# First attention: the rests of the queries as halves of 256 columns in four units of a head

## The diff under test

`rest_q` gets a parameter that names the halves of a sequence's 512 columns that a call takes, one instruction of 256 columns for each. Within a head, VectorE makes the first half of sequence 0 in unit 2 and its second half in unit 4, the first half of sequence 1 in unit 5 and its second half in unit 6. `qlo_done` is counted up by the second half of each sequence alone. The two calls ahead of the first head take both halves.

```diff
-            def rest_q(h, q, b):
+            def rest_q(h, q, b, halves=(0, 1)):
 
                 dve.wait_ge(q_done, 2 * h + b + 1)
-                sl = slice(b * S, (b + 1) * S)
-                dve.scalar_tensor_tensor(r(qlo[q][:, sl]), bank[2 if b else 0][:, :], DH ** -0.5, rounded(qT[q][:, sl]),
-                                         ALU.mult, ALU.subtract).then_inc(qlo_done, 1)
+                for i in halves:
+                    sl = slice(b * S + i * (S // 2), b * S + (i + 1) * (S // 2))
+                    ins = dve.scalar_tensor_tensor(r(qlo[q][:, sl]), bank[2 if b else 0][:, i * (S // 2):(i + 1) * (S // 2)], DH ** -0.5, rounded(qT[q][:, sl]),
+                                                   ALU.mult, ALU.subtract)
+                    if i:
+                        ins.then_inc(qlo_done, 1)
...
-                    if n in (2, 5) and not last:
-                        rest_q(h + 1, 1 - q, n // 5)
+                    if n in (2, 4, 5, 6) and not last:
+                        rest_q(h + 1, 1 - q, n // 5, (0 if n in (2, 5) else 1,))
```

## The program it belongs to

```python
b, s, _ = x.shape                # 2, 512, 256
qkv = jnp.einsum('bsh,hf->bsf', x, w_qkv).reshape(b, s, 3, N_HEADS, D_HEAD)
...
scores = jnp.einsum('bhqd,bhkd->bhqk', q, k) / jnp.sqrt(jnp.float32(D_HEAD))
probs = jax.nn.softmax(scores, axis=-1)
values = jnp.einsum('bhqk,bhkd->bhkd', probs, v)      # column sums of probs times v
...
out = jnp.einsum('bsf,fh->bsh', values, w_o)
```

## Where the time went without the edit

| what | value |
|---|---|
| time, median of 3 runs | 828.08 us (826.2 to 829.36) |
| the profiled execution's own time | 828.02 us |
| its span | 826.2 us |
| PE busy | 811.3 us (98%) |
| PEld busy | 695.6 us (84%) |
| DVE busy | 627.5 us (76%) |
| ACT busy | 498.0 us (60%) |
| POOL busy | 477.1 us (58%) |
| in the window 140 to 160 us: PE, DVE, ACT, POOL busy | 20.00, 19.07, 15.84, 14.82 us |
| mean granted clock of TensorE | 0.997 of full speed |

### Its profile

The page is one execution under the profiler, slowest core; times in us unless marked ns, Lnnn a source line. Parts: engine busy times, 40 slices in busy tenths (PEclk is TensorE's granted clock), DMA queues, the critical chain, the costliest instruction groups (busy, mean ns, idle before and its releaser), DMA issues.

```text
span 826.2 us, 15580 instructions
## 1 busy us (share of the span) xinstructions
PE 811.3 (98%) x5310; PEld 695.6 (84%) x5310; DVE 627.5 (76%) x1275; ACT 498.0 (60%) x983; POOL 477.1 (58%) x327
## 2 busy tenths in 40 slices
PE   8999999999989999999999999999999999999998
PEld 7888888888857889999999888888898988876687
DVE  6899999999978675775766878687676785437767
ACT  3787877778774575766753475643443535367743
POOL 6577777787674857577575021029947317617820
PEclk9999999999999999999999999999999999999999
DMA  8222222222114376667124050021120010030001
GB/s 347 66 58 77 57 74 51 71 57 77 38 26 177 145 260 175 199 187 194 59 56 122 10 217 1 1 64 40 38 63 18 10 65 1 19 135 3 3 2 52
DMA packets 43506, 68.51 MB, mean 83 GB/s; under 512 B 26112, under 2 KB 29952, under 8 KB 40384
## 3 DMA queue, kind: packets, MB, share of 16 engines
q1 hardware_dynamic: 41920, 63.66, 25.2%
q0 software_dynamic: 1536, 4.20, 1.6%
HBM read 48.44 MB, written 8.39 MB: 69 GB/s over the span
## 4 chain that ended last, share of the span: by engine, by line
PE 83%; DVE 6%; POOL 5%; ACT 2%; issue 2%; DMA 1%; SPq 0%; POOLq 0%; ACTq 0%; DVEq 0%
PE banks L102 25%; PE banks L103 25%; PE banks L104 25%; PE banks L1407 3%; POOL slots L823 2%; POOL arenaC L922 1%; PE banks L1393 1%; PE banks L1023 1%; PE banks L1013 1%; DVE x L1477 1%; DVE arenaB L1925 1%; PE banks L935 1%; POOL arenaB L922 1%; DMA arenaC<-in_wqkv 1%; DVE stats L1482 1%
## 5 line engine op out<-in xcount | busy, mean ns | idle before, releaser
L2189 ACT ACTIVATE banks<-banks,small 128x512 f32<-128x512 f32 x128 | 84.7, 662 | 47.9 <-DVE small L1542 47.8
L104 PE MATMUL banks<-arenaC_rounded,arenaD_rounded 128*128 128x512 f32 (+1 forms) x256 | 89.5, 350 | 0.0
L102 PE MATMUL banks<-xnT_rounded,arenaD_rounded 128*128 128x512 f32 x224 | 87.7, 391 | 0.8 <-POOL arenaC_rounded L788 0.5
L103 PE MATMUL banks<-s_tok_rounded,arenaD_rounded 128*128 128x512 f32 x224 | 87.2, 389 | 0.0
L1542 DVE TENSOR_REDUCE small<-banks 128x1 f32<-128x512 f32 x128 | 86.5, 676 | 0.8 <-PE banks L104 0.8
L104 PE MATMUL banks<-xnT_rounded,arenaD_rounded 128*128 128x512 f32 x192 | 74.8, 389 | 0.0
L104 PE MATMUL banks<-xnT_rounded,arenaC_rounded 128*128 128x512 f32 x192 | 74.7, 389 | 0.0
L102 PE MATMUL banks<-arenaC_rounded 128*128 128x512 f32 (+1 forms) x192 | 71.3, 371 | 0.0
L1564 DVE SCALAR_TENSOR_TENSOR arenaC<-banks,small,arenaC 128x512 f32<-128x512 f32 x96 | 71.2, 741 | 0.0
L103 PE MATMUL banks<-arenaD_rounded,arenaC_rounded 128*128 128x512 f32 (+1 forms) x192 | 68.1, 355 | 0.0
L761 POOL TENSOR_TENSOR arenaD_rounded<-arenaD,arenaC_rounded 128x512 fp32r<-128x512 f32 x32 | 41.4, 1294 | 35.7 <-ACT arenaD L2176 35.7
(11 more groups left out here) (443 smaller groups left out, 2685.1 us busy)
## 6 DMA issues: line engine op xcount, KB each, us to landing
arenaD<-in_wexp SPq DMA_DIRECT2D x8, 1060.0 KB, 5.6
arenaD<-in_wexp SPq DMA_DIRECT2D x8, 1024.0 KB, 5.0
arenaC<-in_wqkv SPq DMA_DIRECT2D x16, 384.0 KB, 3.1
arenaD<-in_wexp SPq DMA_DIRECT2D x8, 512.0 KB, 3.5
g_tok<-arenaC SPq DMA_DIRECT2D x30, 128.0 KB, 2.3
folds<-arenaC SPq DMA_DIRECT2D x30, 128.0 KB, 2.3
slots<-arenaB SPq DMA_DIRECT2D x1, 2560.0 KB, 9.9
arenaC<-slots SPq DMA_DIRECT2D x32, 80.0 KB, 5.0
```

Source lines behind the costliest of these rows:

```text
L102: pe.matmul(o, r(lhs[0]), r(rhs[0]), start=start, stop=False)
L103: pe.matmul(o, r(lhs[0]), r(rhs[1]), start=False, stop=False)
L104: return pe.matmul(o, r(lhs[1]), r(rhs[0]), start=False, stop=stop)
L2189: act.activation(prob[r], prob[r], ACT.Exp, bias=negmax[:, r:r + 1], accum_out=rowsum[:, r:r + 1]).then_inc(exp_done, 1)
```

## Expected

The prediction took TensorE as the limit, barely, at 14.03 us a head against VectorE's 14.12. Waits of +1.0 us and -1.2 us off the end summed to -0.2 us, giving 827.8 us, range 825.3 to 830.8.

## On the chip

The kernel now needs 2.1% more time.

| | before | after |
|---|---|---|
| time, median | 827.96 us | 844.84 us (844.71 to 846.1, 4 runs) |
| ratio | 1 | 1.0207, 95% interval 1.0188 to 1.0225 |
| span of the profiled execution | 826.2 us | 843.0 us |

What follows compares the result with a forecast made beforehand.

Steps and rivals of the forecast that it cites:

- now ends a unit later: Sequence 1's second-half rest in a head: ends about 12.7 us after score 0; the waiting product wants to start at 12.70.
- waits of up to 0.1 us a head: TensorE's product waiting for the late rest: 0.3 us in the first head, up to 0.1 later, together about 1 us.
- the rival's 833: Strongest slower case: late rest holds TensorE 0.4 us in each of 15 heads, 6 us less 1.2; chance of slower 0.13.
- the cost of a half: VectorE's rest instructions: two halves at 0.33 us each, 0.13 us of work more per head.
- VectorE catching up: Halves in units 4 and 6 fill idle time, so VectorE's head shrinks from 14.12 to some 13.75 us.
- 1.2 us off the end of the stage: Head 14's keys and all behind them come about 1.2 us earlier, since unit 5 lags less; this leads into the last head.
- filling VectorE's idle time: Units without a rest or values leave VectorE idle 0.2 us before the reciprocal; 0.33 in units 4 and 6 fills idle time.

## Review

### Why the prediction was wrong

**What was measured and what caused it.** The change made the kernel slower by 2.1%, 844.84 us after 827.96. The main cause: it moves the second half of sequence 0's rest from unit 2 to the end of unit 4 of a head, and `qlo_done`, the counter on which TensorE waits, is counted up for sequence 0 by that half alone. TensorE's projection tile 3, in unit 5, writes the bank that this half reads, and waits for it. In each of 15 heads it starts 1.06 us late and its first products run slower, so that a head takes 15.25 us in place of 14.05: 18.0 us in all. Moved back to unit 2 with the other half, the rest let the kernel take 834.17 us; moved 0.66 us earlier within unit 4, it let TensorE's idle fall by 0.66 us, from 0.90 to 0.24 a head, and the time to 834.99 us. With sequence 1's rest put back instead, 846.01 us were left.

**The step that failed: a wait left out of the sum.** The prediction treated the change as one late rest, that of sequence 1, which "now ends a unit later", and compared it with the tile that waits for it. The diff moves two second halves. That of sequence 0 moves by two units, and the tile that waits for it comes one unit later on TensorE. It was never compared, though the trace of the kernel before has the numbers: sequence 0's rest ended 1.30 us ahead of tile 3, while the accumulation of unit 4 started at 226.93 in that head and leaves VectorE free 0.66 us later, 1.85 us after tile 3 had started at 225.74. In the changed kernel the second half starts 3.57 us behind the first. Counted from the product of score 0 at 127.33 in the changed kernel, the half ends at 136.72, 9.39 us after, and tile 3 wants to start 8.39 us after, 37 products of 0.227. That difference of 1.00 us, with 0.06 us for the signal, is the late start. It does not fade from head to head, because VectorE can't start a head before score 0 is there and then works at its own pace up to unit 4: the row maximum at 128.21 waited for TensorE.

**Tile 5, which the prediction did price.** This is the tile that waits for sequence 1's rest. The prediction forecast waits of up to 0.1 us a head and named 0.4 us a head, 833 us, as the way to a slower kernel. With tile 3's wait taken away by the return of sequence 0's rest to unit 2, tile 5 did hold TensorE, and a head took 14.52 us, 0.47 more than needed. The mechanism was right and its size was missed by a factor of five; the 834.17 us of this kernel are near the rival's 833. The rest ends 12.98 us behind score 0 there (121.30 after 108.32), not 12.7, and a wait costs more than its idle, since the first products behind it follow after 0.33 and 0.24 us in place of 0.227. In the changed kernel itself it costs nothing, as tile 3's wait stands ahead of it in the same head and gives VectorE the time.

**VectorE's load: the cost of a half was right.** It was estimated at 0.33 us; in the changed kernel the next instruction starts 0.33 us behind one. The Trainium skill (Vector Engine (DVE) Microarchitecture Reference, Measured stream behaviour on trn2) gives 1.04 ns per column and about 75 ns per instruction, an estimate of 0.34 us for 256 columns, and the trace agrees. The division alone, with both halves in units 2 and 5, took 830.67 us against 827.72 of the kernel before beside it, ratio 1.0024 (1.0005 to 1.0042); there VectorE's head grew from 14.12 to 14.25 us, by the 0.13 forecast, and TensorE's from 14.05 to 14.25 once VectorE lagged so far that tile 5 waited. VectorE's busy total in the changed kernel rose by 4.9 us, more than the 2.2 us of 32 x 0.07; what makes up the rest is open.

**VectorE catching up, and the end: right in kind.** The prediction expected 1.2 us off the end of the stage, because the last head starts with less lag. In the changed kernel TensorE's wait of 1.3 us ahead of the logits' rows is indeed gone, but there VectorE catches up mostly because TensorE stands still, and 1.3 us are small beside 18.0: 18.0 - 1.3 = 16.7 us, against 16.87 measured at the end of the stage. The catching up alone shows where TensorE does not wait, with both second halves moved to earlier places in units 4 and 6: the wait ahead of the logits' rows fell from 1.26 to 0.40 us, and the column sum just ahead of the last head came 1.64 us late (231.46 in place of 229.82), and the end of the stage only 0.69 us late. So 0.95 us came back, not 1.2.

**It was the place, not the halves.** With the same halves in the same four units, but sequence 0's second half first in unit 4 and sequence 1's ahead of the accumulation in unit 6, the kernel took 828.61 us, ratio 1.0007 (0.9991 to 1.0022): the whole loss is gone. Nothing was gained either: heads of 14.16 us cost 1.64 us, and the end gave 0.95 back. TensorE has 14.05 us of products per head and no idle in this stage before the change, so filling VectorE's idle time had nothing to shorten there.

### What to carry to other kernels

List every signal whose last increment the diff moves, and for each one the consumer; compare the new end with the consumer's wanted start, both counted from the same event (here score 0 of the head), and only then add up. Where the limiting engine has no idle time, a helper's instruction has a deadline, and moving it by 0.66 us moves the time of each head one for one as long as it is late. Take away the largest such wait and the next one shows, so price the second even if the first hides it.

### What the runs showed that was not expected

A wait of TensorE costs more than its idle in the trace: 0.17 us of idle at tile 5 went with 0.47 us longer heads, 0.90 with 1.20. Some 0.16 us of the difference is the modelled end of the product ahead (0.39 - 0.227), some 0.13 us the slower products behind the wait, where the first one's weight load starts with it and not ahead. So a head that is up to 0.2 us too long can show no idle at all: with both rests divided but left in units 2 and 5, heads after the first five or so took 14.25 us in place of 14.05 and not one gap was listed; only the distance between two column sums tells it.
